# One pair order for all tiles, and an interaction in four row groups, in a factorization tower

## What was changed

The first tile is treated as the others are: all 39 fields are gathered before it is split and transposed, and the one pair order (with one set of W0 splits and selection matrices) serves all tiles. The interaction of a group multiplies row groups of 32 partitions (2 batch rows of 16 features) in place of all 128 partitions; two row groups are issued in turn into two PSUM banks. `diag` becomes four times smaller, and is made in one operation per group.

```diff
+ROWT = 32
+RG = P // ROWT
+RB = ROWT // D
-PLAIN_EVERY = 6
-L2_FIRST = 17
+Z_PAIRS = {3: 0, 5: 2}
+Z_TAKEN = {3: (0,), 4: (1,), 5: (2,), 6: (3,)}
...
 def step(n):
-    return (n % GROUPS, n // GROUPS) if n < STEPS0 else divmod(n, KT)
+    return divmod(n, KT)
...
-SELECTIONS = [entry for n in range(GS * KT)
-              for entry in ([("left", left_of(n))] if left_from(left_of(n)) == n else []) + [("right", n)]]
+SELECTIONS = [entry for q in range(GS)
+              for entry in [("left", q)] + [("right", q * KT + k) for k in range(KT)]]
...
-        diag = [sb(f"diag{p}", [P, SUB, BB, MX]) for p in range(2)]
+        diag = [sb(f"diag{p}", [P, SUB, MX, RB]) for p in range(2)]
...
-            sp.dma_start(sel_first[:, :, :], A["sel_first"].bitcast(BF16)).then_inc(s_const, 16)
-            sp.dma_start(w0f[:, :, :], A["w0f"]).then_inc(s_w0, 16)
-            sp.dma_start(w0f_mirror[:, :, :], A["w0f_mirror"]).then_inc(s_w0, 16)
...
-            for p in range(PREPS):
-                t, f0, f1 = prep_part(p)
-                for f in range(f0, f1):
+            for t in range(TILES):
+                for f in range(NF):
                     nc.gpsimd.indirect_dma_start(
                         out=emb[:, t, f * D:(f + 1) * D], out_offset=None, in_=A[f"tbl_{f}"],
                         in_offset=bass.IndirectOffsetOnAxis(ap=ids[:, t, f:f + 1], axis=0),
-                    ).then_inc(s_gather[p], 16)
+                    ).then_inc(s_gather[t], 16)
...
-            def take_z(q, j):
-                act.wait_ge(s_z, q * SUB + j + 1)
+            def take_z(q, r):
+                act.wait_ge(s_z, q * RG + r + 1)
                 t, g = divmod(q, GROUPS)
-                b0 = g * GB + j * BB
-                nc.scalar.copy(z_sb[t % 2][:, :, b0:b0 + BB].rearrange("n m b -> n b m"),
-                               turn_bank("z", q, j)[:, 0:BB * MX].rearrange("n (b m) -> n b m", m=MX)).then_inc(s_z_sb, 1)
+                to = z_sb[t % 2][:, :, g * GB:(g + 1) * GB].rearrange("n m (j r c) -> n m j r c", j=SUB, r=RG)
+                nc.scalar.copy(to[:, :, :, r, :],
+                               turn_bank("z", q, r)[:, 0:MX * SUB * RB].rearrange("n (m j c) -> n m j c", j=SUB, c=RB),
+                               ).then_inc(s_z_sb, 1)
...
-            def spread(q, j):
-                if j == 0:
-                    dve.wait_ge(s_m, q + 1)
+            def spread(q):
+                dve.wait_ge(s_m, q + 1)
                 if q >= 2:
-                    dve.wait_ge(s_z, (q - 2) * SUB + j + 1)
-                e_m = e_bank(q)[:, j * NF:(j + 1) * NF].unsqueeze(1)
-                nc.vector.tensor_tensor(diag[q % 2][:, j, :, 0:NF], e_m.to_broadcast([P, BB, NF]),
-                                        own[:, :].unsqueeze(2).to_broadcast([P, BB, NF]),
+                    dve.wait_ge(s_z, (q - 1) * RG)
+                e_m = turn_bank("e", q, 0)[:, 0:SUB * NF].rearrange("p (j m) -> p j m", j=SUB).unsqueeze(3)
+                nc.vector.tensor_tensor(diag[q % 2][:, :, 0:NF, :], e_m.to_broadcast([P, SUB, NF, RB]),
+                                        own_row[:, :].unsqueeze(1).unsqueeze(1).to_broadcast([P, SUB, NF, RB]),
                                         ALU.mult).then_inc(s_diag, 1)
...
-            def interact(q, j):
-                if j == 0:
+            def interact(q, r0):
+                if r0 == 0:
                     pe.wait_ge(s_x1, q + 1)
-                pe.wait_ge(s_diag, q * SUB + j + 1)
-                nc.tensor.matmul(take_turn("z", q, j)[:, 0:BB * MX], x1_sb[q % 2][:, j, :],
-                                 diag[q % 2][:, j, :, :].rearrange("p b m -> p (b m)"),
-                                 start=True, stop=True).then_inc(s_z, 1)
+                    pe.wait_ge(s_diag, q + 1)
+                banks = [take_turn("z", q, r).rearrange("n (m j c) -> n j m c", j=SUB, c=RB, m=P // (SUB * RB) * SUB)
+                         for r in (r0, r0 + 1)]
+                for j in range(SUB):
+                    for r in (r0, r0 + 1):
+                        rows = slice(r * ROWT, (r + 1) * ROWT)
+                        last = nc.tensor.matmul(banks[r - r0][:, j, 0:MX, :], x1_sb[q % 2][rows, j, :],
+                                                diag[q % 2][rows, j, :, :], start=True, stop=True)
+                        if j == SUB - 1:
+                            last.then_inc(s_z, 1)
...
             transpose_parts(0, 0)
             transpose_parts(0, 1)
-            pe.wait_ge(s_w0_parts, 4)
             pe.wait_ge(s_from_ctx, M1)
-            for n in range(STEPS0):
-                selections(picks(n))
-                layer1(n)
-                if n < STEPS_FIRST and n % SPAN in (TRANSPOSE, TRANSPOSE + 1):
-                    transpose_parts(n // SPAN + 1, n % SPAN - TRANSPOSE)
-            turn_x1(0)
-            for q in range(AHEAD):
-                turn_e(q)
-            for q in range(GROUPS):
-                if q + 1 < GROUPS:
-                    turn_x1(q + 1)
-                for j in range(SUB):
-                    interact(q, j)
-                if q + AHEAD < GROUPS:
-                    turn_e(q + AHEAD)
+            selections(AHEAD)
+            pe.wait_ge(s_w0_parts, 2)
             pe.wait_ge(s_w1, 16)
-            transpose_parts(prep_of(1), 0)
-            transpose_parts(prep_of(1), 1)
-            layer2(0, 0, L2_FIRST // 3)
-            selections(SELECTIONS.index(("left", STEPS0)) + AHEAD)
-            layer2(0, L2_FIRST // 3, L2_FIRST)
             pe.wait_ge(s_wt, 16 * 4)
 
-            for q in range(GROUPS, GS):
+            for q in range(GS):
                 for k in range(KT):
...
-                        if k >= KT - SUB:
-                            interact(q - 1, k - (KT - SUB))
+                        if k in Z_PAIRS:
+                            interact(q - 1, Z_PAIRS[k])
```

More of the change, by code:

```diff
@@ L76, in prep_of @@
-def prep_of(t):
-    return t + len(FIRSTS)
+STEPS = GS * KT
 def step(n):
-    return (n % GROUPS, n // GROUPS) if n < STEPS0 else divmod(n, KT)
-def steps_of(q):
-    return STEPS0 - GROUPS + q + 1 if q < GROUPS else (q + 1) * KT
+    return divmod(n, KT)
 def plain(n):
     q, k = step(n)
-    if k == KT - 1:
-        return False
-    return n % PLAIN_EVERY == PLAIN_EVERY - 1 if q < GROUPS else early(q) and k in PLAIN_EARLY
+    return early(q) and k in PLAIN_EARLY
 def splits(n):
     return sum(not plain(i) for i in range(n + 1))
-def left_of(n):
-    return n if n < STEPS0 else STEPS0 + n // KT - GROUPS
@@ L112, in left_from @@
[L112 to L119, removed]
-SELECTIONS = [entry for n in range(GS * KT)
-              for entry in ([("left", left_of(n))] if left_from(left_of(n)) == n else []) + [("right", n)]]
-def picks(n):
[L130 to L134, removed]
+SELECTIONS = [entry for q in range(GS)
+              for entry in [("left", q)] + [("right", q * KT + k) for k in range(KT)]]
@@ L135, in picks @@
+def picks(n):
+    last = min(n + AHEAD, STEPS - 1)
+    group_ends = last + 1 < STEPS and (last + 1) % KT == 0
     return SELECTIONS.index(("right", last)) + 1 + group_ends
 def layer2_part(n):
-    if n < STEPS0:
-        return None
[L143 to L148, removed]
+    t, i = n // (KT * GROUPS) - 1, n % (KT * GROUPS)
+    if t < 0:
+        return None
+    share = 2 if t < TILES - 2 else 3
+    m0 = (i - KT) * share
@@ L149, in layer2_part @@
     return (t, m0, min(m0 + share, NF)) if 0 <= m0 < NF else None
 def mlp_tile(q):
-    return {GROUPS + 2: 0, 3 * GROUPS: 1, GS - 1: 2}.get(q)
+    return {2 * GROUPS: 0, 3 * GROUPS: 1, GS - 1: 2}.get(q)
 def early(q):
-    return q % GROUPS == GROUPS - 1 and GROUPS < q < GS - 1
+    return q % GROUPS == GROUPS - 1 and q < GS - 1
 def turns():
-    out = [("z", q, j) for q in range(GROUPS) for j in range(SUB)]
-    out += [("parts", prep_of(1), half) for half in range(2)]
-    for q in range(GROUPS + 1, GS):
+    out = [("parts", 0, half) for half in range(2)]
@@ L170, in turns @@
+    for q in range(1, GS):
         if early(q):
-            out += [("parts", prep_of((q + 1) // GROUPS), half) for half in range(2)]
+            out += [("parts", (q + 1) // GROUPS, half) for half in range(2)]
         out.append(("e", q - 1, 0))
-        out += [("z", q - 1, j) for j in range(SUB)]
-    return out + [("e", GS - 1, 0)] + [("z", GS - 1, j) for j in range(SUB)]
+        out += [("z", q - 1, r) for r in range(RG)]
+    return out + [("e", GS - 1, 0)] + [("z", GS - 1, r) for r in range(RG)]
@@ L249, in x_bank @@
         def x_bank(q):
[L251 to L261, removed]
+            return ps_x[q % 2]
         s_ids = sem("s_ids")
@@ L271, in cin_tower @@
         s_w0_parts = sem("s_w0_parts")
+        s_own_row = sem("s_own_row")
         s_ones = sem("s_ones")
-        s_gather = [sem(f"s_gather{p}") for p in range(PREPS)]
-        s_zero = sem("s_zero")
+        s_gather = [sem(f"s_gather{t}") for t in range(TILES)]
         s_hi = sem("s_hi")
@@ L368, in take_left, with split_hi @@
```

(204 more changed lines are left out.)

98 lines of the change are left out of this document (15 added, 83 removed).

## The program it belongs to

```python
e = stack([tbl_f[ids[:, f]] for f in range(39)], axis=1)      # 512 x 39 x 16
X0 = Xi = e
for W in (W0, W1):                                            # 39*39 x 128, 39*128 x 128
    z  = einsum('bmd,bnd->bdmn', X0, Xi).reshape(B, D, -1)
    Xi = einsum('bdp,po->bod', z, W)
    res.append(Xi)
z = sum(concatenate(res, axis=1), axis=-1)                    # 512 x 256
h = concatenate([z, dense_ctx], axis=1)                       # 512 x 272
h = relu(h @ W_top1 + b_top1); h = relu(h @ W_top2 + b_top2)
y = h @ W_top3
```

## The kernel as it stood

| | |
|---|---|
| timed, median of three | 311.8 us |
| span of the profiled execution | 456.9 us |
| TensorE matmul busy | 250.0 us (55%), 1272 instructions |
| TensorE weight load busy | 176.7 us (39%) |
| VectorE busy | 205.6 us (45%) |
| ScalarE busy | 181.0 us (40%) |
| GpSimd busy | 150.1 us (33%) |
| mean granted TensorE clock | 0.79 of full speed |

### Profiler output for the unedited kernel

How to read it: one execution, slowest core, us unless ns; L and a number is a source line. 1 busy time by engine, 2 the same in 40 slices (tenths; PEclk the granted TensorE clock), 3 DMA queues, 4 the chain that set the end, 5 groups by cost and what they waited for, 6 DMA issues and landing times. The chain is left out here.

```text
span 456.9 us, 3876 instructions
## 1 busy us (share of the span) xinstructions
PE 250.0 (55%) x1272; PEld 176.7 (39%) x1272; DVE 205.6 (45%) x312; ACT 181.0 (40%) x287; POOL 150.1 (33%) x160
## 2 busy tenths in 40 slices
PE   2402521002002311023388869995999969999978
PEld 1101210001001100001245448773668748788767
DVE  1405510004000200101557558979799888877610
ACT  1205410001004010000476974667676756765632
POOL 5777777777777777740000000000000000000000
PEclk9999955555555555556578999998899989999999
DMA  6900000000000000000000000000000000000000
GB/s 210 357 7 7 7 7 7 7 7 7 7 7 7 9 7 7 7 4 0 0 0 0 1 0 2 1 1 0 0 2 1 0 1 2 0 1 1 1 1 0
DMA packets 7867, 7.89 MB, mean 17 GB/s; under 512 B 4061, under 2 KB 6685, under 8 KB 7720
## 3 DMA queue, kind: packets, MB, share of 16 engines
q1 hardware_dynamic: 2856, 6.36, 3.8%
q0 software_dynamic: 4992, 1.29, 2.7%
HBM read 7.64 MB, written 0.00 MB: 17 GB/s over the span
## 5 line engine op out<-in xcount | busy, mean ns | idle before, releaser
L342 POOL DMA_INDIRECT emb<-in_tbl,ids x156 | 149.9, 961 | 50.0 <-issue 47.3
L550 DVE TENSOR_TENSOR pairs<-bank,left 128x512 f32<-128x512 f32 (+1 forms) x112 | 77.1, 690 | 134.6 <-remote 81.1
L705 PE MATMUL bank<-parts_t,sel_first 117*128 117x512 bf16 (+1 forms) x56 | 25.2, 524 | 112.9 <-issue 82.9
L372 ACT COPY left<-bank 128x512 f32<-128x512 f32 x40 | 23.4, 586 | 129.6 <-remote 98.9
L381 ACT CAST pairs_hi<-pairs 128x512 fp32r<-128x512 f32 (+1 forms) x104 | 65.0, 626 | 24.2 <-DVE pairs L550 21.5
L563 DVE TENSOR_TENSOR pairs_lo<-pairs,pairs_hi 128x512 fp32r<-128x512 f32 x88 | 60.1, 683 | 2.3 <-ACT pairs_hi L381 1.8
L705 PEld LDWEIGHTS bank<-parts_t,sel_first 117*128 117x128 bf16 (+1 forms) x56 | 4.9, 109 | 132.2 <-issue 99.4
L395 ACT COPY z_sb<-bank 128x320 f32<-128x320 f32 x64 | 44.7, 724 | 22.0 <-PE bank L758 21.6
L536 DVE COPY parts_t<-bank 117x1024 bf16<-117x1024 bf16 x6 | 26.6, 4428 | 50.0 <-issue 41.2
L768 PEld LDWEIGHTS bank<-z_sb,w 128*128 128x128 f32 x312 | 43.5, 201 | 6.7 <-ACT z_sb L395 2.0
L758 PE MATMUL bank<-diag,x_sb 128*128 128x320 f32 x128 | 44.4, 441 | 2.9 <-ACT z_sb L395 2.5
(11 more groups left out here) (73 smaller groups left out, 271.1 us busy)
## 6 DMA issues: line engine op xcount, KB each, us to landing
emb<-in_tbl,ids POOLq DMA_INDIRECT x156
w<-in_w SPq DMA_DIRECT2D x1, 2496.0 KB
wt<-in_wt SPq DMA_DIRECT2D x2, 512.0 KB
w0f<-in_w0f SPq DMA_DIRECT2D x1, 448.0 KB
w0f_mirror<-in_w0f_mirror SPq DMA_DIRECT2D x1, 448.0 KB
w<-in_w SPq DMA_DIRECT2D x1, 448.0 KB
w_mirror<-in_w_mirror SPq DMA_DIRECT2D x1, 448.0 KB
sel_first<-in_sel_first SPq DMA_DIRECT2D x1, 409.5 KB
```

The lines of the kernel that those rows point to most:

```text
L342: nc.gpsimd.indirect_dma_start(out=emb[:, t, f * D:(f + 1) * D], out_offset=None, in_=A[f"tbl_{f}"], in_offset=bass.IndirectOffsetOnAxis(a ...
L550: nc.vector.tensor_tensor(pairs[n % PRING][0:r, :], sel_bank("right", n)[0:r, :], left[l % 2][0:r, :], ALU.mult).then_inc(s_pairs, 1)
L705: nc.tensor.matmul(ps_sel[s % AHEAD][0:rows, :], pick, parts_t[p % 2][:, g * GB:(g + 1) * GB, :].rearrange("r b d -> r (b d)"), start=True ...
```

## Expected

With TensorE and VectorE both nearly full at 13.0 us a group, 65 us of start, 208 for sixteen groups and 30 of tail gave 303 us; 4 us off made 299, range 285 to 316.

## Timing with the edit

Run time went up by 1.8%.

The kernel after takes 317.0 us (median of four, 315.87 to 317.1) against 311.4 before, a ratio of 1.0176 with a 95% interval of 1.0145 to 1.0206: slower by 5.5 us. The profiled execution has a span of 314.0 us; its own time was 315.9, so this profile stands for the timed runs from its start, which that of before did only in its second half. This profiled execution was the fastest of the four, by 1.1 us. Timed runs of before have spans of about 309.3 us.

What follows compares the result with a forecast made beforehand.

Steps and rivals of the forecast that it cites:

- The change must wait for the first tile's 39 gathers, and its groups start near 65 us.: First tile's start: 39 gathers landed at about 54 us, then one preparation of about 11 us instead of three.
- Sixteen groups at 13.0 us and 30 us of tail give 303.: Whole kernel: 65 us start, 208 us for sixteen groups at the profiled pace of twelve, 30 us of tail.
- The gathers take part of this back ... I take 4 us off 303: Later tiles: last tile's gathers land near 200 us, some five groups and the tail follow; net gain 4 us, giving 299.
- If two row groups run side by side, the interaction falls from 2.2 us a group towards 1.6.: TensorE's interaction in each group: 2.2 us falls towards 1.6 if side by side; if not, short matmuls cost more.
- VectorE surely gains 1.3 us a group.: VectorE in each group: one spread of 0.48 us replaces four, a gain of about 1.3 us a group.
- The way to slower that I named: TensorE's interaction: short passes at 0.115 us each, 32 taking 3.7 us a group against 2.2; ends near 321 us; slower 0.20.

## Review

### Why the prediction was wrong

**The main cause.** Behind its first tile the new order wants each tile's embeddings sooner than the stream of gathers brings them, and waits away nearly all that it saves. With every tile's embeddings taken from plain loads early on, so that no tile waits for a gather, the change took 266.6 us and the kernel before 295.9; with the gathers, 317.0 and 311.4. So the gathers cost the change 50.4 us and the kernel before 15.6. Of the 50.4, 36.9 go with the first tile's gathers, for which the prediction had allowed: with the second, third and fourth tile freed of theirs, the change took 303.5 and came to its third tile at 143.7 us instead of 157.3. The other 13.5 go with those three, and they make a change that would be 7.5 us faster 5.5 us slower. Freeing only the second tile of its gathers left the time at 317.0, since the third, whose gathers land at about 157 us, then waited 13.18 us in place of 1.46.

**Why slower, not merely as fast.** Counted from the third tile's first preparation step to the end, the kernel before has 456.9 - 307.05 = 149.9 us left in its profile, so in a timed run with a span of 309.3 it would begin that step at about 159.4 us. The change begins it at 157.3, 2.1 us earlier, but has 314.0 - 157.3 = 156.7 us left, 6.8 more. The difference of 4.7 us is what its profiled run, the fastest of four, lost; the medians are 5.5 apart. Two parts of the 6.8 are seen. One is the tail at the lower clock: its 78 passes of layer two take 11.03 us instead of 8.97, and with the old interaction put back (8 rows at a time, all 128 partitions) the time fell by 2.8 us, to 314.1. The other is in the third tile, where TensorE is nearly always busy: from its last copy of transposed parts to the fourth tile's, the change takes 220.10 - 163.57 = 56.5 us and the kernel before 365.72 - 313.25 = 52.5. ScalarE's timeline of the kernel before:

```profile
307.05 1.24 ACT L354 CAST parts<-emb 128x624 bf16<-128x624 f32 x1
...
313.25 4.43 ACT L365 COPY parts_t<-bank 117x1024 bf16<-117x1024 bf16 x1 [0.77 <-PE bank L682]
...
365.72 4.43 ACT L365 COPY parts_t<-bank 117x1024 bf16<-117x1024 bf16 x1 [0.77 <-PE bank L682]
```

The row groups are not the cause there, since with the old interaction put back the stretch took 220.04 - 163.07 = 57.0 us. The change moved the first tile's perceptron into it (`mlp_tile`: from group 6, in the second tile, to group 8). Three of its pieces in the change's timeline; the first is followed by seven more of its size:

```profile
181.14 0.38 PE L637 MATMUL bank<-z_sb,wt 128*128 128x128 f32 x2
...
187.48 2.05 PE L645 MATMUL bank<-h_sb,wt 128*128 128x128 f32 x16
...
192.36 0.60 PE L652 MATMUL bank<-h_sb,wt 128*1 128x128 f32 x4
```

From 181.14 to 183.09, and then 2.05 and 0.60: at most 4.6 us of TensorE, as the ends overlap with what follows, which fits the 4.0. This move was not run by itself, so that share is read, not shown.

**"The change must wait for the first tile's 39 gathers, and its groups start near 65 us."** Right: the change's first selection came at 64.7.

**"Sixteen groups at 13.0 us and 30 us of tail give 303."** The sum stands for a kernel that waits for its first tile's gathers alone: that one took 303.5, with 205.1 us for its sixteen groups, 12.8 each. It is partly luck that it fits so closely, as the tail was 2 us longer than counted, and the 2 us by which a time exceeds its span were left out. But the 13.0 us were of twelve groups whose tiles had their gathers in time, and in the change the sixteen took 282.1 - 64.7 = 217.4 us, 13.6 each: the second tile waited 11.64 us for its gathers, and TensorE then ran at half clock. From the first tile's last copy of transposed parts to the second's it took 51.5 us, and 38.9 with the waits taken away.

**"The gathers take part of this back ... I take 4 us off 303."** This is the step that failed. The later tiles' gathers were to take back a part of a gain; they cost 13.5 us, and the gain of 4 was not there either, which is nearly all of the 18 us between 299 and 317.0. I had the last tile's landing near 200 us, but never asked when each tile would be needed: 39 gathers at (158.1 + 47.2) / 156 = 1.32 us are 51 us a tile, while with all tiles loaded early the first tile's stretch takes 38.9 us and the second's 51.6. So a kernel that starts with its first tile's last gather can't be ahead of the stream at its third tile.

**"If two row groups run side by side, the interaction falls from 2.2 us a group towards 1.6."** They do run side by side, but almost nothing was gained: two calls at 1.05 us are 2.10 us a group. The records of one call of 16 passes show it, starts in ns, each row from its own first:

```
matmuls       0    6  174  180  285  291  397  403  509  515 ...
weight loads  0    7  108  115  218  224  330  336  442  447 ...
```

Two row groups start 6 ns apart, and the next two 174 ns behind the first pair and 111 to 112 ns behind each later one; the pairs of weight loads follow each other every 108 to 112 ns. Layer two's passes, with 128 columns to stream and a whole load each, run at 8.97 / 78 = 115 ns, so a pair with 80 columns costs about what one pass with 128 does. That the weight loads set this pace is read from the records, not shown by a run. The Trainium skill ("TensorE: Matmul & The Clock Gate", Part 3, Packing small matmuls) says that matmuls of different row groups run at the same time, and gives 3.07 times for four tiles of K = 32 and N = 512. The trace agrees on the first, with 6 ns between starts; at N = 80 in fp32, with two row groups in turn, the gain is not there. Four in turn were not run.

**"VectorE surely gains 1.3 us a group."** It did: the spreads' busy time fell from 27.4 to 7.6 us, 1.24 a group, and it was worth nothing, since with the four spreads a group put back the kernel ran alike up to its tail.

**The way to slower that I named,** every short pass at 0.115 us and TensorE at 321 us, was not it: 16 passes took 1.05 us, so they cost about that by the pair. (How 321 comes about isn't said; 16 times 3.7 - 2.2 us on 303 would be 327.) The row groups did cost time, mainly at the lower clock: 2.8 us in the change, and 10.7 when they were put alone into the kernel before, where a call then took 2.00 us.

### What to carry to other kernels

Before an early, costly start is traded for a cheaper late one, write down when each tile's input lands beside when the tile will want it; work saved ahead of the last such wait is lost up to the length of that wait, and work pushed behind it is paid in full. A wait taken away in one place proves a gain only if the next input is there too: free one tile, then all of them, and compare. Where TensorE runs small row tiles with little between, look at the granted clock in that stretch and in the one behind it.

### What the runs showed of the hardware that was not expected

The granted clock stayed at 0.50 through a stretch filled with matmuls of 32 rows: with the row groups put alone into the kernel before, from 103 to 127 us matmul records cover 18.83 of 24 us at 0.50. The same work in matmuls of 128 rows also began at the low clock, but was soon at full: its records cover 12.36 of 15 us, at 0.94 on the whole. At the last interaction of the change the clock fell too (0.52 from 294 to 295 us, 1.00 in the kernel with the old interaction put back), and the full-size passes behind it took 11.03 us for 78 instead of 8.97. The waits between the calls are longer too with the row groups (0.90 to 0.94 us, against 0.33 to 0.87), so whether the 32 rows or the waits are the reason is open.

ScalarE's copy of 128x320 values of z took 444 ns on average in the change and 724 ns in the kernel before (728 with the old interaction put back into the change). All read 320 neighbouring values of a bank; the change writes them two neighbours at a time, the others one by one at a stride.

The profiled execution of before, 456.9 us, stood for none of its timed runs in the first half: from 53 to 220 us its engines stood still in turn while GpSimd gathered. The kernel before without waits for gathers, with the same gathers running, had a span of 294.8 us for a time of 297.0. What held that one execution up is open.
